# Token rows and the residual put in by transposition, the decay carried by the normalised rows, and a shorter root for the key norm

### What does this kernel compute?

```python
tok = concatenate([main, xl, xr, yu, yd], -1)          # 196 x 128 of an image
h = concatenate([layernorm(tok) * ln_g + ln_b, txt])   # 324 x 128 of an image
X = layernorm(h)
q, k, v = xpos(X @ Wq), group_norm(xpos(X @ Wk)), X @ Wv      # 8 heads of 16
q = q * sigmoid(q)
out = ((q @ k.T) * decay) @ v          # decay[n, m] = 0.9 ** (n - m) for n >= m, else 0
h = h + relu(out + X)
h = h + experts(layernorm(h))          # the best of 8 experts of each row, and a shared one
```

### Which lines change?

The order of each engine's list is kept. Five things change:

- The columns of the patch projection are ordered so that the 128 rows of the token matrix need no rearrangement: the matmul with a selection matrix becomes a transposition with the identity, into which the shifted columns are added as before.
- The factor of 0.9 to the power -n is put on the reciprocal deviation of the layer norm, in one more GpSimd multiply of 128 by 3 elements between the power operation and the signal to VectorE. So X carries it, the tables of cos and sin are multiplied by its inverse for q and k, and the copy of v has no scale.
- The residual X enters the mix by a transposition with the identity in place of the matmul with the diagonal matrix.
- The root of the key variances takes eight VectorE operations in place of eleven: the shift and the subtraction of the guess become one, and of three Newton steps of three operations one of four and one of three are left. The pieces in which the list holds them keep their places; the last piece has one operation in place of four.
- The constants shrink by the selection matrix (128 columns) and the diagonal matrices (384 columns).

```diff
-        NEWTON = 11
+        NEWTON = 8
...
                 nc.gpsimd.tensor_tensor(rstd[:, 0:2 * TILES], var_sb[:, 0:2 * TILES],
                                         const("minus_half")[:, 0:1].broadcast_to([P, 2 * TILES]),
-                                        ALU.pow).then_inc(s["ln_rstd_s"], 1)
+                                        ALU.pow).then_inc(s["ln_root_s"], 1)
+                pool.wait_ge(s["ln_root_s"], a + 1)
+                nc.gpsimd.tensor_tensor(rstd[:, 0:TILES], rstd[:, 0:TILES], const("gamma_neg"),
+                                        ALU.mult).then_inc(s["ln_rstd_s"], 1)
...
                 nc.scalar.activation(mine, qkv_ps[:, 2 * P:3 * P].rearrange("p (r e d) -> p r e d", e=2, d=HD),
-                                     ACT.Identity,
-                                     scale=const("gamma_neg")[:, t:t + 1]).then_inc(s["v_done"], 1)
+                                     ACT.Copy).then_inc(s["v_done"], 1)
...
-                    nc.tensor.matmul(tok_ps(i)[0:HALF, t, :], grid_sb[:, i % 2, at:at + HALF],
-                                     const("select_same"), start=True, stop=False)
+                    nc.tensor.matmul(tok_ps(i)[0:HALF, t, :], grid_sb[:, i % 2, at:at + HALF], ident,
+                                     start=True, stop=False, is_transpose=True)
...
-                diag = const("gamma_neg_diag")[0:w, t * P:t * P + w]
-                nc.tensor.matmul(mix_ps[:, 0:w], xin[0:w, i % 3, t, :], diag, start=True, stop=False)
+                nc.tensor.matmul(mix_ps[:, 0:w], xin[0:w, i % 3, t, :], ident[0:w, 0:w],
+                                 start=True, stop=False, is_transpose=True)
...
                     if k == 0:
-                        ins = nc.vector.tensor_scalar(bits, v.bitcast(I32), 1, None, ALU.logical_shift_right)
-                    elif k == 1:
-                        ins = nc.vector.tensor_scalar(bits, bits, -1.0, float(0x5f3759df), ALU.mult, ALU.add)
-                    elif k % 3 == 2:
+                        ins = nc.vector.tensor_scalar(y.bitcast(I32), v.bitcast(I32), -0.5, float(0x5f3759df),
+                                                      ALU.mult, ALU.add)
+                    elif k == 1 or k == 5:
                         ins = nc.vector.tensor_tensor(y2, y, y, ALU.mult)
-                    elif k % 3 == 0:
-                        ins = nc.vector.scalar_tensor_tensor(out=y2, in0=y2, scalar=-0.5, in1=v,
+                    elif k == 2:
+                        ins = nc.vector.tensor_tensor(y2, y2, v, ALU.mult)
+                    elif k == 3:
+                        ins = nc.vector.scalar_tensor_tensor(out=y2, in0=y2, scalar=-10.0 / 3.0, in1=y2,
+                                                             op0=ALU.add, op1=ALU.mult)
+                    elif k == 4:
+                        ins = nc.vector.scalar_tensor_tensor(out=y, in0=y2, scalar=5.0, in1=y,
+                                                             op0=ALU.add, op1=ALU.mult)
+                    elif k == 6:
+                        ins = nc.vector.scalar_tensor_tensor(out=y2, in0=y2, scalar=-0.5 * 0.375 ** 3, in1=v,
                                                              op0=ALU.mult, op1=ALU.mult)
...
                 if at(3):
-                    newton(n - 3, 7, 11)
+                    newton(n - 3, 7, 8)
...
-            c[:w, lo:lo + P] = table[a:a + w]
+            c[:w, lo:lo + P] = table[a:a + w] * GAMMA ** pos[:, None]
...
-    w = np.concatenate([inp["L0_tok_W_main"]] + [m.reshape(HD, 768) for m in (a, ay, b, by)])
+    w = np.concatenate([inp["L0_tok_W_main"]] + [m.reshape(HD, 768) for m in (a, b, ay, by)])
```

More of the change, by code:

```diff
@@ L48 @@
 CONST_LAYOUT = [
-    ("identity", P), ("select_same", P), ("select_neighbours", 4 * HD), ("minus_half", 2),
+    ("identity", P), ("select_neighbours", 4 * HD), ("minus_half", 2), ("gamma_neg", TILES),
     ("causal", P), ("block_diag", P), ("before", P), ("ones", P), ("cos", TILES * P), ("sin", TILES * P),
-    ("gamma_neg", TILES), ("gamma_pos", TILES), ("gamma_neg_diag", TILES * P), ("head_of_two", 2),
+    ("gamma_pos", TILES), ("head_of_two", 2),
     ("descending", EXPERTS), ("tile_start", SLOT_TILES),
@@ L287, in build @@
             patch_done grid_done tok_done tok_stat tok_meanvar tok_rstd_s tok_shift_s tok_normed tok_scaled_s h_done
-            ln1_stat ln1_meanvar xin_done norm_vars ln_rstd_s shift_s k_vars newton_k v_init xt_done xt_copied
+            ln1_stat ln1_meanvar xin_done norm_vars ln_root_s ln_rstd_s shift_s k_vars newton_k v_init xt_done xt_copied
             qkv_done rot_done v_done qk_done gn_sum_s gn_mean_s k_cent_s gn_sq_s gn_var_s tok_vareps
@@ L792, in near_copies @@
                         (64, (0, GRID), (0, GRID), (1, GRID), (0, GRID - 1), 64),
-                        (96, (0, GRID), (0, GRID), (0, GRID - 1), (1, GRID), 96),
-                        (0, (1, GRID), (0, GRID - 1), (0, GRID), (0, GRID), 64),
+                        (96, (0, GRID), (0, GRID), (0, GRID - 1), (1, GRID), 64),
+                        (0, (1, GRID), (0, GRID - 1), (0, GRID), (0, GRID), 96),
                         (32, (0, GRID - 1), (1, GRID), (0, GRID), (0, GRID), 96)):
@@ L1461, in newton @@
                 v, y, y2 = var_sb[:, cols], guess[:, cols], square[:, cols]
-                bits = y.bitcast(I32)
                 for k in range(lo, hi):
@@ L1468, in newton @@
                     if k == 0:
-                        ins = nc.vector.tensor_scalar(bits, v.bitcast(I32), 1, None, ALU.logical_shift_right)
-                    elif k == 1:
-                        ins = nc.vector.tensor_scalar(bits, bits, -1.0, float(0x5f3759df), ALU.mult, ALU.add)
-                    elif k % 3 == 2:
+                        ins = nc.vector.tensor_scalar(y.bitcast(I32), v.bitcast(I32), -0.5, float(0x5f3759df),
+                                                      ALU.mult, ALU.add)
+                    elif k == 1 or k == 5:
                         ins = nc.vector.tensor_tensor(y2, y, y, ALU.mult)
-                    elif k % 3 == 0:
-                        ins = nc.vector.scalar_tensor_tensor(out=y2, in0=y2, scalar=-0.5, in1=v,
+                    elif k == 2:
[8 more added lines that the diff above has]
+                        ins = nc.vector.scalar_tensor_tensor(out=y2, in0=y2, scalar=-0.5 * 0.375 ** 3, in1=v,
                                                              op0=ALU.mult, op1=ALU.mult)
                     else:
-                        if k == NEWTON - 1 and i > 0:
+                        if i > 0:
                             dve.wait_ge(s["k_norm_s"], i)
-                        ins = nc.vector.scalar_tensor_tensor(
-                            out=rstd[:, cols] if k == NEWTON - 1 else y, in0=y2, scalar=1.5, in1=y,
-                            op0=ALU.add, op1=ALU.mult)
+                        ins = nc.vector.scalar_tensor_tensor(out=rstd[:, cols], in0=y2, scalar=1.5 * 0.375, in1=y,
+                                                             op0=ALU.add, op1=ALU.mult)
                     ins.then_inc(s["newton_k"], 1)
@@ L1822, in _ @@
             mask(12, 2)
-            newton(13, 7, 11)
+            newton(13, 7, 8)
             rotate(14, 1)
@@ L1849, in _ @@
             rotate(15, 1)
-            newton(14, 6, 11)
+            newton(14, 6, 8)
             residual(13, 2)
@@ L1871, in _ @@
             residual(14, 0)
-            newton(15, 7, 11)
+            newton(15, 7, 8)
             mask(14, 2)
@@ L1950, in constants @@
     put("ones", 1.0)
-    same = np.zeros((P, P), f)
-    same[:64, :64] = np.eye(64)
     eye = np.eye(HD)
[L1955 to L1958, removed]
     near = np.zeros((P, 4 * HD), f)
-    for n, src in enumerate((B, A, BY - 64, AY - 64)):
+    for n, src in enumerate((112, 64, 48, 0)):
         near[src:src + HD, n * HD:(n + 1) * HD] = eye
@@ L1974, in constants @@
         w, a = WIDTH[t], START[t]
+        pos = np.arange(a, a + w, dtype=np.float64)
         for name, table in (("cos", cos), ("sin", sin)):
             lo = CONST_AT[name][0] + t * P
-            c[:w, lo:lo + P] = table[a:a + w]
-        pos = np.arange(a, a + w, dtype=np.float64)
+            c[:w, lo:lo + P] = table[a:a + w] * GAMMA ** pos[:, None]
         c[:w, CONST_AT["gamma_neg"][0] + t] = GAMMA ** -pos
         c[:w, CONST_AT["gamma_pos"][0] + t] = GAMMA ** pos
-        lo = CONST_AT["gamma_neg_diag"][0] + t * P
-        c[:w, lo:lo + w] = np.diag(GAMMA ** -pos)
     put("head_of_two", i[:, None] % 32 // HD == np.arange(2)[None, :])
@@ L2003, in lay_out @@
     by = np.concatenate([sy[:, :, 8:], zero], axis=2)
-    w = np.concatenate([inp["L0_tok_W_main"]] + [m.reshape(HD, 768) for m in (a, ay, b, by)])
+    w = np.concatenate([inp["L0_tok_W_main"]] + [m.reshape(HD, 768) for m in (a, b, ay, by)])
     params = np.zeros((P, PAR_COLS), np.float32)
-    params[:, 0] = np.concatenate([inp["L0_tok_b_main"], inp["L0_tok_b_sx"], inp["L0_tok_b_sy"],
```

(5 more changed lines are left out.)

### Where does the old version spend its time?

The page is one execution under the profiler, slowest core; times in us unless marked ns, Lnnn a source line. Parts: engine busy times, 40 slices in busy tenths (PEclk is TensorE's granted clock), DMA queues, the critical chain, the costliest instruction groups (busy, mean ns, idle before and its releaser), DMA issues.

```text
span 477.7 us, 12531 instructions
## 1 busy us (share of the span) xinstructions
PE 434.8 (91%) x3774; PEld 353.4 (74%) x3775; DVE 279.4 (58%) x953; ACT 234.7 (49%) x564; POOL 288.3 (60%) x327
## 2 busy tenths in 40 slices
PE   3579999999999989998799999999999999999991
PEld 3446667777776767765566677668999999999990
DVE  1257999999999999999964560011333333333330
ACT  2455576777776668775844633432333233323320
POOL 4356656575666657566452557750677777776771
PEclk9777999999999999999979999999999999999997
DMA  8941002323312232111101237623678888887830
GB/s 310 362 144 52 15 15 75 95 78 102 103 39 79 75 95 80 52 29 52 52 13 39 85 97 243 192 83 91 206 244 256 258 248 269 243 275 243 257 114 0
DMA packets 48498, 64.01 MB, mean 134 GB/s; under 512 B 6278, under 2 KB 37512, under 8 KB 48322
## 3 DMA queue, kind: packets, MB, share of 16 engines
q1 hardware_dynamic: 43778, 54.57, 37.7%
q0 software_dynamic: 4384, 8.06, 5.3%
q10 hardware_dynamic: 288, 0.77, 0.5%
HBM read 49.42 MB, written 12.27 MB: 129 GB/s over the span
## 4 chain that ended last, share of the span: by engine, by line
PE 60%; DVE 12%; ACT 9%; issue 5%; POOL 1%; POOLq 0%; ACTq 0%; DVEq 0%
PE bank L1398 9%; PE quad L1415 9%; PE bank L1228 8%; PE quad L1217 6%; PE quad L1405 4%; PE bank L1405 4%; PE quad L1074 4%; ACT near_sb L796 4%; DVE work L1512 3%; PE bank L1091 2%; PE bank L1030 2%; PE bank L1102 2%; DVE square L1475 2%; DVE rot_b L1499 2%; PE bank L1000 2%
## 5 line engine op out<-in xcount | busy, mean ns | idle before, releaser
L657 POOL DMA_INDIRECT out<-work,token_buf x48 | 49.0, 1021 | 22.0 <-issue 19.2
L648 POOL DMA_INDIRECT work<-base_rows,token_buf x48 | 49.1, 1023 | 17.2 <-issue 16.0
L987 PE MATMUL bank<-x_sb,patch_w_sb 128*128 128x196 f32 x180 | 49.3, 377 | 5.9 <-DMA patch_w_sb<-in_patch_w 5.9
L1512 DVE TENSOR_TENSOR work<-quad,const_sb 98x784 f32<-98x784 f32 (+1 forms) x48 | 50.3, 1048 | 6.6 <-PE quad L1074 4.7
L1415 PE MATMUL quad<-w_sb,x_sb 128*128 x384 | 50.8, 275 | 0.0
L1398 PE MATMUL bank<-row_t,w_sb 128*128 128x128 f32 x384 | 50.8, 275 | 0.0
L604 POOL DMA_INDIRECT sorted_rows<-packed,slot_of x41 | 40.1, 977 | 14.9 <-issue 11.9
L1415 PEld LDWEIGHTS quad<-w_sb,x_sb 128*128 128x128 f32 x384 | 46.7, 192 | 0.2 <-issue 0.2
L945 ACT ACTIVATE row_t<-bank 128x128 f32<-128x128 f32 x48 | 13.3, 278 | 68.0 <-PE bank L1385 68.0
L1398 PEld LDWEIGHTS bank<-row_t,w_sb 128*128 128x128 f32 x384 | 46.7, 192 | 0.0
L1030 PE MATMUL bank<-qkv_w_sb,xin_t 128*128 128x384 f32 x96 | 43.0, 531 | 3.7 <-ACT xin_t L774 2.8
(11 more groups left out here) (153 smaller groups left out, 987.3 us busy)
## 6 DMA issues: line engine op xcount, KB each, us to landing
w_sb<-in_w SPq DMA_DIRECT2D x48, 512.0 KB
x_sb<-in_x SPq DMA_DIRECT2D x15, 588.0 KB, 4.4
token_buf<-sorted_rows SPq DMA_DIRECT2D x48, 66.0 KB
rows<-base_rows SPq DMA_DIRECT2D x10, 256.0 KB, 4.3
base_rows<-rows SPq DMA_DIRECT2D x10, 256.0 KB, 4.0
w_sb<-in_w SPq DMA_DIRECT2D x1, 2048.0 KB, 8.9
base_rows<-rows SPq DMA_DIRECT2D x16, 98.0 KB
base_rows<-rows SPq DMA_DIRECT2D x16, 64.0 KB
```

The costliest lines, as they stand in the source:

```text
L648: nc.gpsimd.indirect_dma_start(out=base_c[:, off % 4, :], out_offset=None, in_=base_rows, in_offset=bass.IndirectOffsetOnAxis(ap=id_of(off ...
L657: nc.gpsimd.indirect_dma_start(out=out_rows, out_offset=bass.IndirectOffsetOnAxis(ap=id_of(off), axis=0), in_=fin_c[:, off % 4, :], in_off ...
L987: mm = nc.tensor.matmul(patch_ps(i), patch_w_sb[:, k, :], x_sb[:, i % 3, k, :], start=(k == 0), stop=(k == KC - 1))
L1512: nc.vector.tensor_tensor(probs[0:w, t % 2, :, 0:w].rearrange("p (r e) n -> p r e n", e=2), score_ps(t), const("causal")[0:w, 0:w].unsquee ...
```

### How fast was the old version?

| | before |
|---|---|
| median of 3 runs | 478.73 us (477.93 to 480.87) |
| the profiled execution's own time | 479.79 us |
| its span in the profile | 477.7 us |
| TensorE matmul busy | 434.8 us (91%) |
| VectorE busy | 279.4 us (58%) |
| ScalarE busy | 234.7 us (49%) |
| GpSimd busy | 288.3 us (60%) |

### Faster or slower?

The edit saved 0.96% of the run time.

The changed kernel took 474.62 us (median of 14 runs), the kernel before 478.86 us in the runs beside it: 0.9904 of the time, 95% interval 0.9876 to 0.9932, so 4.2 us less. The ratio is taken over the fast runs alone (one of the 14, of 480.45 us, was a slow one), so it is not quite the quotient of the two medians. The profiled execution after took 473.94 us with a span of 472.0 us.

The account below looks back on a forecast made before the run. VectorE, busy 37.46 of 40 us, was taken to set the pace; 3 us from the passes, about 1.5 and 1 us at the ends, less 0.4, made about 5 us: 473.5 us, range 467.5 to 478.5.

Parts of the forecast that it names:

- The shorter key root saves 0.6 us of a pass on VectorE: Last piece of the key root in each image pass: three VectorE operations of about 0.2 us fewer, 0.6 us saved.
- the third step: Steady image passes: VectorE sets the pace, so most of TensorE's perhaps 0.6 us a pass from transpositions ends as waiting.
- The new GpSimd multiply has no slack and is paid at the key sum: Last rotated tile of each pass: the multiply delays GpSimd's addition and stalls VectorE's key sum, about 0.4 us.
- The ends give 2 us: Last three images about 1.5 us, shorter constants and last key roots another 1 us; last layer norm gives back 0.4.
- The strongest way to a slower kernel: Each pass: the multiply costs 0.71 us, losing more at the key sum than the root gains; time 481 us.

Follow-up runs that it names:

- the decay on the normalised rows alone: Kernel before with the GpSimd multiply, residual by transposition, v copied without scale and matching cos and sin tables, root still eleven operations: 482.88 us, 1.0072.

### Why was the prediction right in its total and wrong in one of its steps?

The forecast was 473.5 us in a range of 467.5 to 478.5; the time is 474.62 us, 4.2 us below before. That sum came out of steps of which some held, one was mis-sized and one did not hold. In what follows a pass is one turn of the image pipeline, from one key sum (VectorE's sum over the rotated keys of an image) to the next, on average over images 3 to 10: 13.78 us before and 13.46 us after.

*The shorter key root saves 0.6 us of a pass on VectorE.* Right where it stands: 0.65 us at the end of the root. How much of it reached the pass is told under the third step.

*The new GpSimd multiply has no slack and is paid at the key sum.* Right in its mechanism, mis-sized in its term. I had estimated 0.4 us from the power operations (0.71 us with two columns, 1.34 with six), as if any GpSimd instruction had their fixed cost. The multiply of three columns took 0.19 us, and it moved the GpSimd addition that the key sum waits for by 0.26 us. With the whole change but for the multiply, whose factor VectorE put on in the operation that adds epsilon, the passes took 13.23 us on average in place of 13.46 (one, in which TensorE's clock fell, left out), so it costs 0.23 us of a pass. With the decay on the normalised rows alone, at the old root, the kernel was slower than before: 482.88 us, with a pass of 13.97 us in place of 13.78.

*VectorE's list sets the pace, so in steady passes most of TensorE's saving ends as waiting for VectorE.* This is the step that failed. I took it from VectorE's 37.46 busy us of 40; the same row of the trace of before shows TensorE at 38.43. It holds only while the root is long: the token rows by transposition alone took the pass from 13.78 to 13.70 us. With the shorter root alone the pass fell to 13.58 us, so of the 0.65 us saved only 0.20 reached it. VectorE waited 0.21 us in every other pass for the scores of the second tile, and 0.12 to 0.16 us more at the residual of the second tile, both times for TensorE; the residual of the third tile came later too. Adding the token rows by transposition to the root gave 13.43 us, adding the residual by transposition instead 13.40, and adding both 13.23 us. TensorE's saving, which I had put down as mostly lost, is worth 0.35 us of a pass once VectorE's list is shorter. I had sized it at 0.6 us of TensorE's time. The matmuls of the token rows took 0.28 us less in its list, and the stretch with the third tile's residual 0.12 to 0.17 us less; if the other two residuals save as much, that is 0.64 to 0.79 us (an estimate).

So the main cause is this: VectorE's list got 0.65 us shorter by the root, the transpositions made TensorE's results come early enough for most of that to count, and the multiply took part of it back. The shorter root alone took the pass from 13.78 to 13.58 us and the two transpositions on top of it to 13.23 (0.55 us in all); the multiply gave 0.23 us of that back, and 13.46 us are left. The traces before and after have the same sum. A pass of 13.70 us became one of 13.43: 0.65 us less by the root, 0.12 more by the wait at the third residual, 0.26 more by the multiply. The passes of 13.88 us, every other one before, are gone, which is 0.08 us on average, and one pass of 13.65 takes back 0.03. In whole times the kernel with the shorter root alone (475.08 us, 0.9916 of before, interval 0.9891 to 0.9941) is not told apart from the whole change (0.9904, 0.9876 to 0.9932): what the transpositions added, the multiply took back for the greater part. TensorE's list is not the only thing ahead of the scores that came late: in the kernel with the root alone TensorE waited 0.58 us for ScalarE's shifted copies just before the token rows. No run made those copies faster, so how much of the pass hangs on them is open.

The difference of 0.32 us, over the 13 passes between the key sums of images 0 and 13, is 4.2 us; the trace shows 4.7 us there (179.83 us before, 175.10 after). I had forecast 0.2 us of a pass, 0.6 less 0.4, and 3 us in all. That the total came so near is in part luck: the multiply was put at nearly twice its cost, the root was taken to bring its 0.6 us whatever TensorE did, and the passes gave more than was put down for them while the ends gave less.

*The ends give 2 us: 1.5 where TensorE carries the chain, 1 for constants and last roots, less 0.4 for the last layer norm.* Not settled in its parts. The first key sum came 0.50 us sooner, 31.78 against 32.28 us; but kernels with the constants of before had it anywhere from 31.68 to 32.85 us, so this isn't shown to come from the shorter constants. The last power operation of the layer norms came 6.2 us sooner (260.99 against 267.20 us); the span ended 5.7 us sooner. Between image 13 and the end the balance is thus about 0.5 us, from 5.2 to 5.7 us, so the two ends gave about 1 us in these traces. They are single executions, 5.9 us apart in their own times (479.79 and 473.94 us) where the medians are 4.2 apart, and in both of them TensorE's clock fell to half in one stretch between the steady passes and the expert tiles, which is told below.

*The strongest way to a slower kernel, a multiply as dear as the shortest power operation,* did not come about: 0.19 us, not 0.71.

### What carries over to other kernels?

When two engines run nearly equally long lists in a pipeline, shortening one shows only until the other's next result is late; here, in 40 us of the image stage of the kernel before, VectorE was busy for 37.46 and TensorE for 38.43 us. The shorter root alone brought 0.20 us of a pass, the shorter token rows alone 0.08, and together they brought 0.35. Look for the operation whose result is awaited with no slack before adding anything, however small, ahead of it on its engine: here 0.19 us of a three-column multiply on GpSimd, ahead of the addition that the key sum waits for, cost 0.23 us of every pass, and putting the same factor into a VectorE instruction that was already there cost nothing that shows (0.17 us with it and without).

### What did the runs show of the hardware?

Two short VectorE operations, both of whose inputs lie in the SBUF (the on-chip buffer that holds the kernel's tensors), lasted until just behind the GpSimd operation that ran when they started. The timeline of the kernel after:

```profile
116.20 0.18 DVE L1473 TENSOR_TENSOR square<-guess 128x24 f32<-128x24 f32 x1
...
116.90 0.86 POOL L559 TENSOR_TENSOR k_cent<-k_cent,par_sb 128x384 f32<-128x384 f32 x1
...
116.96 0.85 DVE L1483 SCALAR_TENSOR_TENSOR square<-square,var_sb 128x24 f32<-128x24 f32 x1
```

Operations of the root on 24 columns take 0.18 us; the one that meets a GpSimd multiply of 384 columns is shown for 0.85 us and ends at 117.81 us, just behind the GpSimd instruction (117.76 us). The kernel before has this too, with 0.76 us. The profile shows such a wait as busy time, not as idle time. The offset of the layer norm (L1605) likewise went from 0.15 us to 0.36 when the multiply pushed the GpSimd addition that makes the last rotated tile over it: it ended at 125.60 us, the addition at 125.58. This second wait costs nothing here, since the key sum needs the addition anyway. The Trainium skill, page "SBUF — State Buffer", section "Who interferes with whom", states that a VectorE instruction with two SBUF inputs contends with a GpSimd instruction that reads SBUF. The trace agrees, with 0.85 us against 0.18.

A float32 multiplication by a selection or diagonal matrix shows as two matmul records, the transposition of the same tile as one: with the token rows by transposition alone, two of them in each of 16 images, the trace has 3742 matmul records in place of 3774. The copy of v without a scale took ScalarE 272 ns on average in place of 362 with a scale for each row.

Between the steady passes and the expert tiles, TensorE's granted clock fell to half once in each of the two traces, at different places. Busy time by stretch, of the kernel after:

```profile
204.00:208.00 4.00, 2.82 (x30) 1.80 (x28) 3.52 (x11) 3.16 (x9) 2.49 (x4) 1.00 0.21 57
208.00:212.00 4.00, 2.90 (x28) 1.80 (x32) 3.75 (x18) 3.21 (x10) 2.04 (x4) 0.86 0.02 4
212.00:216.00 4.00, 4.00 (x30) 2.15 (x27) 2.28 (x6) 0.71 (x3) 2.91 (x4) 0.50 0.09 23
```

And of the kernel before:

```profile
232.00:236.00 4.00, 2.89 (x30) 1.68 (x29) 3.71 (x13) 3.96 (x8) 2.22 (x4) 1.00 0.32 86
236.00:240.00 4.00, 2.98 (x28) 2.66 (x28) 3.91 (x13) 1.27 (x4) 1.91 (x3) 0.92 0.19 54
240.00:244.00 4.00, 4.00 (x31) 2.31 (x31) 3.61 (x17) 2.06 (x3) 1.78 (x3) 0.50 0.00 0
```

The granted clock (the column behind GpSimd's) went from 1.00 to 0.50, so from 2.4 to 1.2 GHz. In the 4 us ahead of the row in which it falls TensorE was busy for 2.82 us in the kernel after and for 2.89 us in the kernel before. In the kernel after this fell into the pass from image 13 to 14, which took 14.27 us. That pass took 12.24 us in the kernel before, and 11.57 to 11.68 us in the four kernels with the shorter root and no multiply, in which the clock did not fall there: a difference of 2 to 2.7 us, of which the multiply may be a part. In the kernel before it came later, in part among the first shared expert matmuls. So a trace of one execution can show 2 us at one place that another shows elsewhere; the lengths of undisturbed passes don't hang on it.
